# Rotary queries with a ScalarE copy, and two chunks combined at once

## What was changed

ScalarE copies the queries from PSUM to SBUF with their halves exchanged (`qshift`), once VectorE's cosine product of them is done. VectorE multiplies that copy by the sines in one product over all 128 partitions, in place, where it made two products of 64 partitions. The combination takes two chunks (banks 5 and 6) at once: its small steps cover both, and its three 128-column steps come in pairs. The weighings move from c = 0, 4, 16, 21 to 3, 5, 17, 19, the first three scores from 13, 15, 18 to 16, 18, 20, and the turning from c = 2 to 6. The functions that form queries wait for `qshift` too.

```diff
-    SC_AT = [13, 15, 18, 23, 26, 29]
+    SC_AT = [16, 18, 20, 23, 26, 29]
-    AV_AT = {0: 0, 4: 1, 16: 2, 21: 3}
+    AV_AT = {3: 0, 5: 1, 17: 2, 19: 3}
...
         for u in range(NU):
-            q.wait_ge(*at("rope", u))
+            q.wait_ge(*at("qmul", u))
...
+        def qshift(u):
+
+            a.wait_ge(*at("rope", u))
+            if u >= 2:
+                a.wait_ge(*at("qadd", u - 2))
+            a.activation(rt2[u % 2][0:64], bank(u % 2)[64:128], ACT.Copy)
+            a.activation(rt2[u % 2][64:128], bank(u % 2)[0:64], ACT.Copy).then_inc(*up("qshift", u))
+
         for u in range(NU):
+            qshift(u)
...
-            rotate(bank(j), tab[j], rt1[j], rt2[j]).then_inc(*up("rope", u))
+            v.tensor_tensor(rt1[j], bank(j), tab[j][0], ALU.mult).then_inc(*up("rope", u))
+            v.wait_ge(*at("qshift", u))
+            v.tensor_tensor(rt2[j], rt2[j], tab[j][1], ALU.mult).then_inc(*up("qmul", u))
 
         def combine(u, p):
...
-            v.wait_ge(*at("mav", (u, p)))
-            v.reduce_sum(sm[:, 0:2], win, axis=AX.X)
+            v.wait_ge(*at("mav", (u, p + 1)))
+            v.reduce_sum(resh(sm[:, 0:4], (2, 2)), win, axis=AX.X)
             v.drain()
-            v.reciprocal(sm[:, 2:4], sm[:, 0:2])
+            v.reciprocal(sm[:, 4:8], sm[:, 0:4])
             v.drain()
-            v.tensor_tensor(sm[:, 4:6], sm[:, 2:4], a01[:, 2 * Q:2 * Q + 2], ALU.mult)
+            v.tensor_tensor(sm[:, 8:12], sm[:, 4:8], a01[:, 2 * Q:2 * Q + 4], ALU.mult)
             v.drain()
-            v.tensor_tensor(sm[:, 6:7], sm[:, 4:5], sm[:, 5:6], ALU.add)
-            r1, r2 = utm[2 * j], utm[2 * j + 1]
-            v.tensor_scalar(r1, U[:, 0:128], sm[:, 4:5], None, ALU.mult)
+            v.tensor_tensor(sm[:, 12:14], resh(sm[:, 8:12], (2, 2))[:, :, 0], resh(sm[:, 8:12], (2, 2))[:, :, 1],
+                            ALU.add)
+            for i in range(2):
+                v.tensor_scalar(utm[2 * i], bank(5 + i)[:, 0:128], sm[:, 8 + 2 * i:9 + 2 * i], None, ALU.mult)
             v.drain()
-            v.scalar_tensor_tensor(r2, U[:, 130:258], sm[:, 6:7], r1, ALU.mult, ALU.add)
+            for i in range(2):
+                v.scalar_tensor_tensor(utm[2 * i + 1], bank(5 + i)[:, 130:258], sm[:, 12 + i:13 + i], utm[2 * i],
+                                       ALU.mult, ALU.add)
             v.drain()
...
-            v.scalar_tensor_tensor(ob, U[:, 260:388], sm[:, 5:6], r2,
-                                   ALU.mult, ALU.add).then_inc(*up("comb", (u, p)))
+            for i in range(2):
+                v.scalar_tensor_tensor(obf[(u % 2) * 4 + p + i], bank(5 + i)[:, 260:388],
+                                       sm[:, 9 + 2 * i:10 + 2 * i], utm[2 * i + 1],
+                                       ALU.mult, ALU.add).then_inc(*up("comb", (u, p + i)))
 
         for u in range(NU + 1):
             if u < NU:
                 rope(u)
             if u >= 1:
-                for p in range(4):
-                    combine(u - 1, p)
+                combine(u - 1, 0)
+                combine(u - 1, 2)
...
             if u >= 2:
                 pe.wait_ge(*at("rope", u - 2))
+                pe.wait_ge(*at("qshift", u - 2))
...
-                if u >= 2 and c == 2:
+                if u >= 2 and c == 6:
                     otrans(u - 2)
```

More of the change, by code:

```diff
@@ L175, in program @@
     obf = [att.bf16(128) for _ in range(8)]
-    usm = [att.f32(8) for _ in range(2)]
+    usm = [att.f32(16) for _ in range(2)]
     x2v = XCR[2].again().f32(8192)
@@ L191, in program @@
              "sq", "meanback", "varback", "ln", "rs1", "tables", "kvhalf", "krope", "vmul", "vdone",
-             "mkv", "mvt", "c1v", "c1p", "mq", "rope", "qadd", "msc", "sig", "mav", "comb", "mtr", "ocopy",
+             "mkv", "mvt", "c1v", "c1p", "mq", "rope", "qshift", "qmul", "qadd", "msc", "sig", "mav", "comb", "mtr", "ocopy",
              "c2v", "c2p"]
@@ L1140, in rope @@
                 v.wait_ge(*at("qadd", u - 2))
-            rotate(bank(j), tab[j], rt1[j], rt2[j]).then_inc(*up("rope", u))
+            v.tensor_tensor(rt1[j], bank(j), tab[j][0], ALU.mult).then_inc(*up("rope", u))
+            v.wait_ge(*at("qshift", u))
+            v.tensor_tensor(rt2[j], rt2[j], tab[j][1], ALU.mult).then_inc(*up("qmul", u))
         def combine(u, p):
[L1144 to L1148, removed]
+            sm = usm[p // 2]
+            s0 = bank(5)[:, 128:129]
+            win = bass.AP(s0.tensor, s0.offset, [s0.ap[0], (512, 2), (130, 2), (130, 2)])
             Q = (u % 2) * 4 + p
-            ob = obf[(u % 2) * 4 + p]
-            v.wait_ge(*at("mav", (u, p)))
-            v.reduce_sum(sm[:, 0:2], win, axis=AX.X)
+            v.wait_ge(*at("mav", (u, p + 1)))
+            v.reduce_sum(resh(sm[:, 0:4], (2, 2)), win, axis=AX.X)
             v.drain()
-            v.reciprocal(sm[:, 2:4], sm[:, 0:2])
+            v.reciprocal(sm[:, 4:8], sm[:, 0:4])
             v.drain()
-            v.tensor_tensor(sm[:, 4:6], sm[:, 2:4], a01[:, 2 * Q:2 * Q + 2], ALU.mult)
+            v.tensor_tensor(sm[:, 8:12], sm[:, 4:8], a01[:, 2 * Q:2 * Q + 4], ALU.mult)
             v.drain()
-            v.tensor_tensor(sm[:, 6:7], sm[:, 4:5], sm[:, 5:6], ALU.add)
-            r1, r2 = utm[2 * j], utm[2 * j + 1]
-            v.tensor_scalar(r1, U[:, 0:128], sm[:, 4:5], None, ALU.mult)
+            v.tensor_tensor(sm[:, 12:14], resh(sm[:, 8:12], (2, 2))[:, :, 0], resh(sm[:, 8:12], (2, 2))[:, :, 1],
+                            ALU.add)
+            for i in range(2):
+                v.tensor_scalar(utm[2 * i], bank(5 + i)[:, 0:128], sm[:, 8 + 2 * i:9 + 2 * i], None, ALU.mult)
             v.drain()
-            v.scalar_tensor_tensor(r2, U[:, 130:258], sm[:, 6:7], r1, ALU.mult, ALU.add)
+            for i in range(2):
+                v.scalar_tensor_tensor(utm[2 * i + 1], bank(5 + i)[:, 130:258], sm[:, 12 + i:13 + i], utm[2 * i],
+                                       ALU.mult, ALU.add)
             v.drain()
@@ L1536, in first @@
             pe.wait_ge(*at("rope", u - 2 if t == 1 else u - 1))
+            pe.wait_ge(*at("qshift", u - 2 if t == 1 else u - 1))
             w = wring[TO % 3]
```

## The program it belongs to

```python
Qr = Q * cos + _rotate_half(Q) * sin          # halves exchanged, the first one negated
for i in range(0, S, half):                   # half = 256
    end = min(i + window, S)                  # window = 512
    attn = jax.nn.sigmoid(einsum('bhqd,bkd->bhqk', Qr[:, :, i:end], Kr[:, i:end]) * scale)
    attn = attn / jnp.sum(attn, axis=-1, keepdims=True)
    wout = jnp.einsum('bhqk,bkd->bhqd', attn, V[:, i:end])
    # out[i:i+half] = (1 - alpha) * out[i:i+half] + alpha * wout[:half]; the rest is set
```

## Where the time went without the edit

| | before |
|---|---|
| time, median of 3 runs | 2599.16 us (2597.71 to 2645.56) |
| the profiled execution | 2605.93 us, span of its slowest core 2604.4 us |
| TensorE (PE) busy | 2402.8 us, 92% |
| VectorE (DVE) busy | 986.5 us, 38% |
| ScalarE (ACT) busy | 946.4 us, 36% |
| GpSimd (POOL) busy | 613.6 us, 24% |
| from 1120 to 1520 us: PE, DVE, ACT busy | 381.79, 335.95, 222.33 of 400 us |
| chain that ended last | PE 59%, DVE 16%, DVEq 9% |

### Its profile

How to read it: one execution, slowest core, us unless ns; L and a number is a source line. 1 busy time by engine, 2 the same in 40 slices (tenths; PEclk the granted TensorE clock), 3 DMA queues, 4 the chain that set the end, 5 groups by cost and what they waited for, 6 DMA issues and landing times.

```text
span 2604.4 us, 38955 instructions; the slowest of 8 cores (2585.8 to 2604.4 us)
## 1 busy us (share of the span) xinstructions
PE 2402.8 (92%) x12994; PEld 1166.3 (45%) x12994; DVE 986.5 (38%) x2581; ACT 946.4 (36%) x1066; POOL 613.6 (24%) x602
## 2 busy tenths in 40 slices
PE   3568999999999569999999999999999898999999
PEld 2444444444444224455445454444444344444444
DVE  5561111111113348888888888401010052222222
ACT  3432322222222215555555555443333232322221
POOL 0021544444442211111111111344444221000000
PEclk8789999999999779999999999999999999999999
DMA  6943655555575853333333333577777885766763
GB/s 213 291 139 117 224 174 173 176 174 171 170 238 172 264 162 98 98 98 99 103 101 103 100 98 98 186 270 254 227 232 232 265 287 165 248 225 212 227 222 111
DMA packets 115762, 469.90 MB, mean 180 GB/s; under 512 B 13680, under 2 KB 13936, under 8 KB 78192
## 3 DMA queue, kind: packets, MB, share of 16 engines
q1 hardware_dynamic: 97648, 408.69, 51.0%
q0 software_dynamic: 17920, 58.73, 5.7%
HBM read 408.65 MB, written 58.72 MB: 179 GB/s over the span
## 4 chain that ended last, share of the span: by engine, by line
PE 59%; DVE 16%; DVEq 9%; DMA 6%; issue 6%; ACT 2%; SPq 1%; POOL 0%; ACTq 0%; POOLq 0%
PE PS L1302 54%; DVEq L1153 5%; DVE arena L1156 3%; DVE arena L1162 3%; DVEq L1161 2%; DVE arena L1084 2%; DVE arena L1154 2%; DVE arena L1158 2%; PE PS L1274 1%; PE PS L1314 1%; DMA arena<-wo 1%; DMA arena<-wb 1%; DMA arena<-x1h 1%; ACT arena L722 1%; ACT arena L706 1%
## 5 line engine op out<-in xcount | busy, mean ns | idle before, releaser
L1302 PE MATMUL PS<-arena 128*128 128x512 bf16 x7104 | 1571.6, 381 | 10.8 <-DVE arena L1018 2.8
L1302 PEld LDWEIGHTS PS<-arena 128*128 128x128 bf16 x7104 | 696.6, 98 | 854.8 <-issue 26.3
L706 ACT ACTIVATE arena<-arena 128x2048 bf16<-128x2048 f32 (+1 forms) x268 | 449.1, 1697 | 495.3 <-PE PS L1302 232.4
L1465 PE MATMUL PS<-arena 128*128 128x512 bf16 x2048 | 555.9, 380 | 0.0
L858 ACT ACTIVATE arena<-PS 128x512 bf16<-128x512 f32 x384 | 228.9, 597 | 298.2 <-PE PS L1484 294.7
L749 ACT ACTIVATE arena<-arena 128x512 f32<-128x512 f32 x145 | 90.5, 628 | 601.9 <-DVE arena L1012 400.6
L1012 DVE SCALAR_TENSOR_TENSOR arena<-PS,arena 128x512 f32<-128x512 f32 x96 | 71.9, 750 | 554.5 <-PE PS L1314 547.1
L1465 PEld LDWEIGHTS PS<-arena 128*128 128x128 bf16 x2048 | 187.9, 98 | 141.6 <-issue 2.8
L650 POOL TENSOR_TENSOR arena<-arena 128x512 bf16<-128x512 f32 x64 | 80.9, 1264 | 611.4 <-DVE arena L1086 611.4
L606 POOL TENSOR_TENSOR arena<-arena 128x512 f32<-128x512 f32 x145 | 184.2, 1270 | 56.6 <-ACT arena L749 56.5
L1010 DVE TENSOR_TENSOR arena<-PS,arena 128x512 f32<-128x512 f32 x64 | 44.2, 691 | 384.4 <-PE PS L1302 368.9
(11 more groups left out here) (118 smaller groups left out, 1351.0 us busy)
## 6 DMA issues: line engine op xcount, KB each, us to landing
arena<-wb SPq DMA_DIRECT2D x128, 1024.0 KB, 7.9
arena<-wq SPq DMA_DIRECT2D x64, 1024.0 KB, 6.3
arena<-wo SPq DMA_DIRECT2D x64, 1024.0 KB, 7.3
arena<-xp SPq DMA_DIRECT2D x24, 1024.0 KB, 12.4
arena<-xr SPq DMA_DIRECT2D x96, 256.0 KB, 2.8
x1h<-arena POOLq DMA_DIRECT2D x96, 256.0 KB, 3.6
arena<-x1h SPq DMA_DIRECT2D x48, 512.0 KB, 8.9
arena<-x1h SPq DMA_DIRECT2D x64, 256.0 KB, 2.9
```

The source lines that it names most:

```text
L706: a.activation(dst[:, 16 - n:16, :], src[:, 16 - n:16, :], ACT.Copy).then_inc(*up("cast", m))
L1302: mm = pe.matmul(b, w[:, c, :], xct[:, c, :], start=(c == 0), stop=(stop and c == NC - 1))
L1465: mm = pe.matmul(bank(u % 2), w[:, c, :], xc[hf][:, c, :], start=(c == 0), stop=(c == NC - 1))
```

## A guess before measuring

It took the attention unit to be bounded by the lengthened way to the weighing, with TensorE idle mid-unit: 11.2 to 11.4 us a unit, 0.65 more, so 64 units add 41 us, giving 2640 us (range 2598 to 2662).

## Timing with the edit

The edit cost 2.7% of the run time.

The changed kernel took 2678.26 us (median of 4 executions), against 2598.43 us before: 1.0274 of the time, with an interval of 1.0214 to 1.0335. One of the four, of 2893.57 us, had a whole die at a lower granted clock, as some executions of the kernel before had too, and the ratios here leave such executions out. The ratio holds two things. In two of the three executions that it rests on (2674.45 and 2682.08 us), two of the eight cores ended some 20 to 40 us after the others; in the profiled one of these they had a lower granted clock in the first feed-forward layer and came late into the attention. The third had no late core and took 2653.50 us. Taken again (the last experiment), the kernel took 2652.26 and 2653.32 us with no core late, about 1.021 of the kernel before. So the change itself costs some 54 us.

The account below looks back on a forecast made before the run.

Parts of the forecast that it names:

- mechanism: In each attention unit VectorE loses work, but the way from query products to the bank-waiting weighing lengthens, so TensorE idles mid-unit.
- The way to the weighing of the third chunk: From the cosine product through copies, sine product and paired combination to that weighing: 6.4 us, against 5.13 before.
- GpSimd's hold on the combination: In the combination's small steps, the wait for GpSimd's addition stays: 0.98 us for two numbers.
- The rest of the unit: Behind that weighing, 14 query products, five scores and two weighings as before, when 5.44 us passed, some 0.5 waiting.
- the 0.5: Part of the 5.44 us from that weighing to the next unit said to be spent waiting: some 0.5 us.
- The 0.65: Time added to each attention unit, which was to take 11.2 to 11.4 us: 0.65 us more than before.
- The way to no loss: If GpSimd's addition no longer held the combination, 0.8 us would fall away: 10.5 us a unit, 2590 us.

Follow-up runs that it names:

- the last experiment: The changed kernel run once more, unaltered; 2652.26 and 2653.32 us with no core late.

## Looking back

### Why the prediction was wrong

The prediction was 2640 us (2598 to 2662); 2678 was measured. Its mechanism was right, its sum was 14 us too small, and the first measurement held some 25 us more that come from two late cores and not from the slower attention.

**The main cause.** The change moves work off VectorE, but puts it in series where it can't be hidden. VectorE makes the cosine product, stands idle 1.45 us while ScalarE copies the two halves one after the other (0.59 us each), and only then makes the sine product and goes on to the combination that gives the bank back to TensorE. With the copies alone added to the kernel before, the time rose by 1.9%; with everything but the copies, by 0.3%; with one copy instead of two, the changed kernel was 0.8% above the kernel before rather than 2.1%. So the serial copies make nearly all of the loss, about 48 of 54 us. (The kernel with one copy leaves out the exchange of the halves.)

**The way to the weighing of the third chunk (p = 2, which needs its PSUM bank back from the first): right.** It was put at 6.4 us after the cosine product; the trace of the changed kernel has 6.40, where before it was 5.13. The copies with their signals (1.45 us), the sine product (0.69 us, as long as the cosine product) and GpSimd's hold on the combination (the product of four numbers took 1.09 us, of which 0.93 were waiting) were all priced from rows of the kernel before. Two small errors cancelled: up to the start of GpSimd's addition the forecast had 2.96 us and the trace 3.04, behind it 3.40 and 3.36.

**The rest of the unit: the term that was mis-sized, and the step that failed.** Before, 5.44 us led from that weighing to the next cosine product, and the prediction took some 0.5 of them for waiting that would go away, which left 4.9. The trace of the changed kernel shows 5.14, so only 0.3 went away; over all units from 1000 to 1640 us the medians are 5.44 and 5.14 us too. The chain of waits shows why: from that weighing, 14 query products, five scores and the other weighing follow each other without a gap for 4.98 us, and VectorE starts 0.16 us later, so that nothing more was to be saved. None of the rows given shows the 0.5. A unit became 11.54 us instead of the 11.2 to 11.4 forecast; over the whole attention 0.86 us a unit came on top instead of 0.65, which is 55 us instead of 41. The 0.65 also set a unit priced from one timeline against the mean of 10.67 us; against the 10.57 us of that timeline it would have been 0.63 to 0.83, where 0.97 was measured.

**The late cores: not forecast.** On 2598 us, 55 us give 2653, which is what the kernel took when it ran again with no core late (2652.26 and 2653.32 us). That lies within the range forecast. The first median lies about 25 us higher. In its profiled execution two cores had a granted clock of 0.84 to 0.85 between 200 and 400 us, where the others had 0.97, in the feed-forward layer that the change doesn't touch, and came some 25 us late into the attention; the other late execution (2682.08 us) has no profile, but its two late cores show mean clocks of 0.960 and 0.966 against 0.972 to 0.977. Why the clock was lower stays open. The range had no term for this, and without it the 14 us alone would not have led out of the range.

**The way to no loss: half right.** It was said that the kernel would be no slower if GpSimd's addition no longer held the combination up. With the addition moved behind the small steps of the first pair, the hold was gone (1.09 us became 0.16), but the first score then waited 0.95 us for the addition, and the kernel came to 1.008 of the time before, not to 0.997.

**Why less work for VectorE bought nothing.** Before, VectorE's list had no gap, so it looked like the engine to relieve. The Trainium skill says so too, in "Perfetto Trace Analysis", section "Optimizing Scalar/DVE Operations": if VectorE is saturated, "offloading some work to Scalar (or even GPSIMD) may make sense". Here it did not pay, as the work came back in series; no run here hands work over without that. VectorE's busy time from 1000 to 1640 us fell from 537.57 to 389.65 us, and it now waits in each unit 1.45 us for ScalarE, 1.5 us for the weighing of the fourth chunk and 0.75 us for the last query product. The pairing of the combinations, which did shorten VectorE's list, is worth nothing by itself (0.3% slower, with the moved list), since a pair hands the first bank back 0.53 us later and only 0.30 us of that come back behind it.

Whether the copies could begin beside the cosine product was not tried: both read one bank of PSUM. The Trainium skill, "PSUM — Partial Sum Buffer", section "PSUM bank collisions raise a hardware error", says that two engines must not access the same bank on the same 32 partitions at once, reads included; no run here shows it.

### What to carry to other kernels

Where a list of one engine and a list of another wait for each other once in each round, the round is a loop, and its length, not the busy time of either engine, is the price: add up the links from one product to the same product of the next round, and ask of each change which link it lengthens. Here the work handed to another engine in the middle of such a loop cost its full duration plus two signals (1.45 us for two copies of 0.59 us), since the first engine had nothing else to do meanwhile; so hand work over where the result is wanted last, or give the first engine its next independent step before the wait. And read a term such as "waiting that goes away" from the products that remain, row by row, and not by eye.

### What the runs showed of the hardware

GpSimd's addition holds up some of VectorE's instructions and not others. The product of four numbers, with both inputs in SBUF, took 1.09 us beside it and 0.16 without it; with the addition moved, two steps of 128 columns with one input in PSUM and one in SBUF (the sums with the second window, L1175 of that run) started 0.39 us after the addition had begun and took 0.61 us for both, as they take without it. The Trainium skill, "SBUF — State Buffer", section "Who interferes with whom", says that a VectorE instruction with two SBUF inputs contends with a GpSimd instruction that reads SBUF, and one with at most one SBUF input, outside the modes that use two ports, does not; the traces agree.

Two independent 128-column steps of VectorE in a row took 0.60 to 0.61 us together in the changed kernel (L1170, L1179), against 0.34 to 0.35 for one: the second cost 0.26 us.

The sine product out of SBUF took 0.69 us, as long as the cosine product with one input in PSUM, and the products of 64 partitions that it replaced had taken 0.68 to 0.69 us each. Half the partitions saved no time, which is what made one product for two look like a gain.
